# One table set for Exp and Ln, diagonals written by ScalarE, and smaller rings, in a fused attention and Mamba kernel

## The chip, the core and the metric

The kernel runs on one core of a Trainium2 chip. The core has TensorE (PE, matrix products), VectorE (DVE), ScalarE (ACT), GpSimd (POOL) and SyncE (SP, which here only issues transfers), 16 DMA engines, an on-chip memory of 128 partitions (SBUF) and an accumulator memory of 128 partitions x 8 banks of 512 floats (PSUM). Each engine runs its own list of instructions in order; semaphores order the lists. The metric is device time in microseconds (us), the median over runs.

## The reference, cut to what matters

Two layers on x of 8 batches x 1024 rows x 512 columns, all in float32. The first is a linear attention with a modulated output; the second, below, is a Mamba block on rows picked by `perm`. Only the second is touched by the change, apart from where its weights are prepared.

```python
h = layernorm(x) * (1 + scale) + shift;  h = h[:, perm]
xm, z = split(h @ W_in)                       # 1024 channels each
xm = silu(conv1d(xm, 4 taps) + conv_b)
dtr, Bm, Cm = split(xm @ W_xp)                # 64, 16, 16 columns
dt = softplus(dtr @ W_dt + b_dt)              # log(1 + exp(.))
# over time t, with 16 states s per channel d:
#   hst = hst * exp(dt_t * A) + dt_t * x_t * B_t;   y = sum_s hst * C_t
y = (y + xm * D_param) * silu(z)
out = x + gate * (y @ W_out)[:, inv_perm]
```

All indices of `perm` lie below 512 here, so 512 rows are computed for each batch (the path `first_chunk`; the other path, `both_chunks`, does not run).

## The kernel before, in words

The first layer takes the first third of the span. The second is one run of eight **turns**, one for each batch. A turn has 128 steps n, and 32 **units** of four steps. A unit U is one state s for half of the channels: four blocks of 128 channels x 512 times. For each step n (N counted through all turns):

- ScalarE writes exp(dt * A) of a block into one of three PSUM banks (`decays`, L1673), three steps ahead of VectorE; with three banks it can go no further ahead, so it waits for scan N - 3.
- VectorE runs the recurrence over the 512 times of one block in one instruction (`scan`, L2029).
- GpSimd has written the input dt * x * B of the whole unit before (`inputs`, L1866), into a ring of four units; it may write unit U when TensorE has read unit U - 4.
- TensorE turns the finished unit tile by tile (`states_turned`, L1435) into one of two PSUM banks, tile t at step 4U + t.
- Tiles 0 to 2 of a unit are multiplied by C and added to the sum by VectorE (`add_states`, L2047), one step behind. Tile 3 is multiplied by C on ScalarE (`scale_state`, L1689), and added to the sum in SBUF by an accumulating DMA that GpSimd issues (`pool_state`, L1904); these DMAs follow one another. For the last four units of all (`DIRECT`) VectorE adds all four tiles, and for tile 3 it first waits until every one of these DMAs has landed.

All other work of a turn is laid between these steps by hand: tables such as `Y_AT`, `INIT_AT` and `W_AT` name the step at which TensorE does something, and lists in `turn` of each engine name the step for the others. What matters for the change, with the steps:

- **Softplus** of dt, once for each half of the channels. ScalarE: Relu and Abs of each block (`split_dt`), then one Exp over 128x2048 (`exp_dt`, L1653, steps 12 and 98) and one Ln over 128x2048 (`log_dt`, L1658, steps 16 and 101). The second is for the next turn. Turn 7 has no step-98 or step-101 work.
- **Silu** on ScalarE: of xm of the next turn (`silu_x`, L1620, steps 43, 61, 74, 79) and of z (`silu_z`, L1631, step 2 for the turn before, and step 105; in turn 7 steps 66 and 78).
- A function needs its table set in ScalarE. Nothing in the source names one; the instruction ACT_TABLE_LOAD stands in the trace where the set was changed.
- **D's part of the sum**: TensorE multiplies x by a diagonal matrix of D (`x_turned`, L1430, steps `INIT_AT`), and ScalarE copies the product into the sum (`start_sum`, L1663). The eight diagonals are written by VectorE at the start of the second layer (L2187), and TensorE waits for all eight before anything else.
- **Normalizing the next batch's rows**: GpSimd gathers them at unit 3, VectorE takes moments at step 10 (L358, L363, L365), GpSimd takes the root at unit 5 (`rows_rsqrt`, L351), just ahead of `inputs` of that unit, and VectorE makes the shift at step 13 (`rows_shift`, L371), which ScalarE uses at step 15.
- **The first layer's last product** for a later batch is spread over the turns: SP loads a 128-row tile `h_in` into a ring of three (at units `H_IN_AT`; 32 and more, or below 0, are in the neighbouring turn), each load waiting for the product three before it; TensorE multiplies it at steps `W_AT` (`project_w`, L1399).

Ahead of turn 0 ScalarE does in `first_chunk` what it does for later batches within turns, Softplus of the first half included.

Of the kernel before, what the change touches and what calls it, by code (L numbers as in the profile page):

```python
# [8 lines left out]
ALU = mybir.AluOpType  # L9
# [49 lines left out]
SCALED_RING = 2  # L59
DVE_TILES = 3  # L60
LAG = 1
SLOTS = 3
W_RING = 3
W_TURNS = BATCH - 1
# [4 lines left out]
Y_AT = (105, 107, 111, 113, 9, 13, 17, 20)  # L69
INIT_AT = (106, 108, 112, 114, 10, 14, 18, 21)  # L70
H_AT = (15, 19, 22, 23)
OUT_AT = (24, 36, 45, 54)
# [5 lines left out]
ADD_W_AT = (7, 30, 32, 37)  # L78
H_IN_AT = (-1, 2, 5, 7, 24, 27, 30, 31)
W_AT = (7, 11, 89, 101, 106, 110, 121, 130)  # L80
# [113 lines left out]
def tiles_of(U):  # L194
    return DVE_TILES if U < DIRECT else CT


def sums_before(U):

    return DVE_TILES * U + (CT - DVE_TILES) * max(U - DIRECT, 0)  # L200

# [774 lines left out]
def layer1(nc, a, g):  # L976
# [15 lines left out]
    with ExitStack() as ctx:  # L992
# [9 lines left out]
        w_in = sb("w_in", [P, W_IN_RING, KD, P])  # L1002
        d_diag = sb("d_diag", [P, KI, P])
        h_t = sb("h1_t", [P, 2, KD, CHUNK])
# [7 lines left out]
        c_t = sb("c_t", [P, 2, CT, STATE])  # L1012
        scaled = sb("scaled", [P, SCALED_RING, CT - DVE_TILES, 512])
        gate = sb("gate_wide", [P, DIM])
# [67 lines left out]
        def state_read(U, t):  # L1082

            if t < tiles_of(U):
                return summed, sums_before(U) + t + 1
            return state_scaled, (CT - DVE_TILES) * U + t - DVE_TILES + 1

# [280 lines left out]
        def _(pe):  # L1368
            pe.wait_ge(d_ready, KI)

            def norm_turned(place, i):
# [54 lines left out]
            def x_turned(place, j):  # L1426

                out = claimed(pe, place, "init", j)
                for t in range(CT):
                    last = nc.tensor.matmul(out[:, t * P:(t + 1) * P], x_row(place, j)[:, t * P:(t + 1) * P], d_diag[:, j, :], start=True, stop=True)  # L1430
                last.then_inc(fills(place, "init", j), 1)
# [161 lines left out]
        def _(act):  # L1593
# [49 lines left out]
            def split_dt(place, j, positive):  # L1643
# [3 lines left out]
                nc.scalar.activation(dt[:, j // 4, j % 4, :], src[:, :], ACT.Abs, bias=column(g, "L1_cond_b_dt", j)).then_inc(empties(place, "dt", j), 1)  # L1647

            def exp_dt(place, half):
                for j in range(4 * half, 4 * half + 4)[-place.ring:]:  # L1650
                    need(act, *read_by(place, "dt", j))
                part = dt[:, half, :, :]
                nc.scalar.activation(part, part, ACT.Exp, scale=-1.0).then_inc(dt_exp, 1)  # L1653

            def log_dt(place, half):
                need(act, dt_exp, 2 * place.it + half + 1)
                part = dt[:, half, :, :]
                nc.scalar.activation(part, part, ACT.Ln, bias=1.0).then_inc(dt_log, 1)  # L1658

            def start_sum(place, j):  # L1660
# [24 lines left out]
            def scale_state(U, t):  # L1685

                need(act, turned, CT * U + t + 1)
                need(act, *pooled(U - SCALED_RING + 1))
                nc.scalar.activation(scaled[:, U % SCALED_RING, t - DVE_TILES, :], state_banks[t % 2][:, :], ACT.Copy,  # L1689
                                     scale=c_t[:, U // UNITS % 2, t, U % STATE:U % STATE + 1]).then_inc(state_scaled, 1)  # L1690

            def turn(b):
                place, prev, more = PLACES[b], b > 0, b < BATCH - 1
                after = PLACES[b + 1] if more else None
                for n in range(BLOCKS):
# [11 lines left out]
                    if N + 3 < BLOCKS * BATCH:  # L1707
                        decays(N + 3)
                    if 0 <= U < DIRECT and n % 4 >= DVE_TILES:
                        scale_state(U, n % 4)  # L1710
                    for j, at in enumerate((111, 113, 117, 119, 16, 19, 23, 26)):
                        if n == at and (j >= 4 or more):
                            start_sum(place if j >= 4 else after, j)
                    if n == 2 and prev:
                        silu_z(PLACES[b - 1], 1)
                    for j, at in enumerate((5, 6, 10, 11)):
                        if n == at:
                            if j == 0:

                                need(act, inputs_ready, UNITS * b)  # L1720
                            split_dt(place, 4 + j, slots[:, (place.slot + 2) % SLOTS, :, :])
# [4 lines left out]
                    if more:  # L1726
# [5 lines left out]
                        for pair, at in enumerate((43, 61, 74, 79)):  # L1732
                            if n == at:
                                silu_x(after, pair)
                        if n == 88:
                            keep_xd(after)
# [17 lines left out]
                    if n == (105 if more else 66):  # L1754
                        silu_z(place, 0)
                    if n == 78 and not more:
                        silu_z(place, 1)

            def first_chunk():
                place = PLACES[0]  # L1760
                for i in range(KD):
                    norm_modulated(place, i, g.mod_l1[:, 0, :])
                for pair in range(KI // 2):
                    first_tap(place, 2 * pair)
                    first_tap(place, 2 * pair + 1)
                    silu_x(place, pair)
                keep_xd(place)
                keep_c(place)
                for j in range(4):
                    split_dt(place, j, g.rows)  # L1770
                exp_dt(place, 0)
                log_dt(place, 0)
                for j in range(4):
                    start_sum(place, j)
                for N in range(3):
                    decays(N)
                for b in range(BATCH):
                    turn(b)

            def both_chunks():  # L1780
# [3 lines left out]
                def body(b):  # L1784
                    for c in range(CHUNKS):
# [11 lines left out]
                        for half in range(2):  # L1797
# [5 lines left out]
                            exp_dt(place, half)  # L1803
                            log_dt(place, half)
                        for j in range(KI):
                            start_sum(place, j)
                        for k in range(BLOCKS):
                            decays_on(it, k)
# [10 lines left out]
        def _(pool):  # L1819
# [80 lines left out]
            def pool_state(U):  # L1900

                need(pool, state_scaled, (CT - DVE_TILES) * (U + 1))
                need(pool, *pooled(U))
                nc.gpsimd.dma_start(acc[:, U // STATE % 2, DVE_TILES:, :], scaled[:, U % SCALED_RING, :, :], accum_op=ALU.add).then_inc(state_pooled, DMA)  # L1904

# [76 lines left out]
        def _(dve):  # L1982
# [77 lines left out]
            def add_states(U, t):  # L2060
# [4 lines left out]
                else:  # L2065
                    need(dve, summed, sums_before(U - 1) + min(t, tiles_of(U - 1) - 1) + 1)
                if t >= DVE_TILES:
                    need(dve, *pooled(DIRECT))
# [143 lines left out]
```

## Time and profile before

| what | us |
|---|---|
| median of 3 runs | 3135.99 (3134.64 to 3136.06) |
| the profiled execution | 3136.52 |
| its span, first to last instruction | 3134.7 |
| busy PE / DVE / ACT / POOL in the span | 2724.0 / 2404.3 / 1615.8 / 1868.2 |
| first scan of turn 0 starts at | 1086.78 |
| from the scan behind step 16 of turn 2 to that of turn 3 | 253.36 |

Busy time is the sum of the instructions of an engine; a group's row in the profile also tells how long the engine sat idle just before its instructions and what ended that. In a timeline row the first two numbers are start and duration in us, then engine, line, operation, and in brackets the idle time before and what ended it.

### The profile page before, as it was taken

The page shows a single profiled execution, that of the slowest core. Times are in us where ns is not written, and L with a number is a line of the kernel's source. Part 1 is how long each engine was busy: PE and PEld are TensorE (multiplying, and loading weights), DVE is VectorE, ACT ScalarE, POOL GpSimd, SP SyncE. Part 2 cuts the span into 40 slices and gives each one's busy share as a digit, 9 for nine tenths or more (in the row PEclk, how much of TensorE's full clock was granted, in tenths as well). Part 3 has the DMA queues.
Part 4 walks back from the last instruction along what each step waited for, and adds up shares of the span by engine and source line. Part 5 has one row for each costly group of instructions (what it writes and reads, how often), then busy time and mean ns, then how long its engine had stood idle before and what let it go on. Part 6 is the DMA issues. An engine that isn't in the chain of part 4 may idle for free. (4 is left out here: it accounts for less than half of the span.)

```text
span 3134.7 us, 32596 instructions
## 1 busy us (share of the span) xinstructions
PE 2724.0 (87%) x11066; PEld 1530.8 (49%) x11066; DVE 2404.3 (77%) x3090; ACT 1615.8 (52%) x2336; POOL 1868.2 (60%) x821
## 2 busy tenths in 40 slices
PE   7999999999999777988978888887897897888974
PEld 3556466456555344554544454444454454445542
DVE  3455445455544499989999999989998999999993
ACT  1222123223322466775775766776676577577550
POOL 0112111212113186887897898798799798789892
PEclk9999999999999778989989989999999998998976
DMA  6012022212215344454664664565566466456563
GB/s 207 7 54 74 27 101 88 88 54 89 85 65 164 107 96 99 108 118 114 142 154 104 152 152 105 140 157 112 128 158 132 105 157 142 111 139 144 146 136 72
DMA packets 261595, 355.28 MB, mean 113 GB/s; under 512 B 21597, under 2 KB 115937, under 8 KB 261434
## 3 DMA queue, kind: packets, MB, share of 16 engines
q1 hardware_dynamic: 202200, 246.46, 25.6%
q0 software_dynamic: 55680, 105.93, 19.6%
q8 instruction: 84, 1.38, 0.2%
q10 hardware_dynamic: 3554, 0.88, 0.1%
q14 instruction: 77, 0.63, 0.1%
HBM read 215.56 MB, written 71.58 MB: 92 GB/s over the span
## 5 line engine op out<-in xcount | busy, mean ns | idle before, releaser
L1866 POOL TENSOR_TENSOR hs<-slots,b_wide 128x2048 f32<-128x2048 f32 x256 | 1227.3, 4806 | 322.0 <-PE bank L1435 244.5
L2029 DVE TENSOR_TENSOR_SCAN hs<-bank,hs 128x512 f32<-128x512 f32 x1024 | 1219.7, 1208 | 48.5 <-ACT bank L1673 43.9
L1673 ACT ACTIVATE bank<-dt,decay 128x512 f32<-128x512 f32 x1024 | 700.4, 692 | 570.3 <-DVE hs L2029 568.9
L1435 PE MATMUL bank<-ident,hs 128*128 128x128 f32 x4096 | 681.1, 294 | 310.4 <-DVE acc L2047 240.8
L1435 PEld LDWEIGHTS bank<-ident,hs 128*128 128x128 f32 x4096 | 507.1, 150 | 848.0 <-DVE acc L2047 319.5
L2047 DVE SCALAR_TENSOR_TENSOR acc<-bank,c_t,acc 128x512 f32<-128x512 f32 x772 | 560.9, 727 | 62.7 <-PE bank L1435 60.6
L1388 PE MATMUL bank<-h_t,w_in 128*128 128x512 f32 x1024 | 509.3, 604 | 1.0 <-ACT h_t L1600 1.0
L1904 POOL DMA_DIRECT2D acc<-scaled x252 | 270.3, 1073 | 31.5 <-DMA acc<-scaled 19.3
L1483 PE MATMUL bank<-w_y,zs 128*128 128x512 f32 x512 | 253.0, 600 | 0.8 <-DVE zs L2148 0.8
L1399 PE MATMUL bank<-w_out,h_in 128*128 128x512 f32 x448 | 234.2, 649 | 1.3 <-ACT dt L1647 1.3
L711 PE MATMUL bank<-z_t,w_k 128*128 128x512 f32 x512 | 221.2, 592 | 0.9 <-ACT z_t L810 0.9
L711 PE MATMUL bank<-rows,z_t 128*128 128x512 f32 x512 | 221.1, 592 | 0.0
L711 PE MATMUL bank<-w_v,z_t 128*128 128x512 f32 x512 | 221.0, 592 | 0.0
L1388 PEld LDWEIGHTS bank<-h_t,w_in 128*128 128x128 f32 x1024 | 169.7, 194 | 82.6 <-issue 82.6
L868 POOL TENSOR_TENSOR x_rs<-x_var,mhalf 128x8 f32<-128x8 f32 x7 | 11.5, 1647 | 330.8 <-DVE x_var L298 330.8
L1689 ACT ACTIVATE scaled<-bank,c_t 128x512 f32<-128x512 f32 x252 | 169.7, 674 | 50.1 <-PE bank L1435 40.8
L873 POOL TENSOR_TENSOR qy<-qy,q_top 128x512 f32<-128x512 f32 x64 | 68.8, 1075 | 185.8 <-DVE q_top L945 185.8
L861 POOL TENSOR_TENSOR y_rs<-y_var,mhalf 128x8 f32<-128x8 f32 x8 | 15.9, 1992 | 254.6 <-DVE y_var L298 254.6
L813 ACT ACTIVATE k_t<-k_t,k_top 128x1024 f32<-128x1024 f32 x32 | 36.8, 1149 | 250.0 <-DVE k_top L915 250.0
L1997 DVE SCALAR_TENSOR_TENSOR slots<-bank,taps,slots 128x511 f32<-128x511 f32 (+2 forms) x192 | 142.1, 740 | 22.4 <-ACT slots L1613 19.9
L711 PEld LDWEIGHTS bank<-w_v,z_t 128*128 128x128 f32 x512 | 97.3, 190 | 122.5 <-issue 122.5
L711 PEld LDWEIGHTS bank<-z_t,w_k 128*128 128x128 f32 x512 | 96.7, 190 | 119.8 <-issue 118.6
(160 smaller groups left out, 3171.3 us busy)
## 6 DMA issues: line engine op xcount, KB each, us to landing
b_wide<-b_rows SPq DMA_DIRECT2D x256, 256.0 KB, 3.6
acc<-scaled POOLq DMA_DIRECT2D x252, 256.0 KB, 4.9
w_in<-in_L_cond_W_in SPq DMA_DIRECT2D x128, 256.0 KB, 3.3
z<-in_x SPq DMA_DIRECT2D x8, 2048.0 KB, 8.8
res<-in_x SPq DMA_DIRECT2D x8, 2048.0 KB, 9.7
h_tiles<-h_t SPq DMA_DIRECT2D x56, 256.0 KB, 3.4
h_in<-h_tiles SPq DMA_DIRECT2D x56, 256.0 KB, 4.8
x_rows<-w_part POOLq DMA_DIRECT2D x28, 512.0 KB, 8.9
```

Of the source, the lines that this page charges most:

```text
L711: last = nc.tensor.matmul(out[:, :], stationary(k), moving(k), start=(k == 0), stop=(k == blocks - 1))
L1388: last = nc.tensor.matmul(work_bank(place, stage, m)[:, :], w_in[:, m % W_IN_RING, k, :], h_t[:, place.par, k, :], start=(k == 0), stop=(k ...
L1399: last = nc.tensor.matmul(work_bank(place, "W", i)[:, :], h_in[:, w % W_RING, k, :], g.w_out[:, k, :], start=(k == 0), stop=(k == KD - 1))
L1435: last = nc.tensor.transpose(bank[:, j * P:(j + 1) * P], hs[:, slot, j, t * P:(t + 1) * P], ident[:, :])
L1483: last = nc.tensor.matmul(work_bank(place, "out", t)[:, :], zs[:, j, t * P:(t + 1) * P], w_y[:, j, :], start=(j == 0), stop=(j == KI - 1))
L1673: nc.scalar.activation(decay_banks[N % 3][:, :], dt[:, H % 2, j, :], ACT.Exp, scale=g.decay[:, 4 * (H % 2) + j, s:s + 1]).then_inc(da_read ...
L1689: nc.scalar.activation(scaled[:, U % SCALED_RING, t - DVE_TILES, :], state_banks[t % 2][:, :], ACT.Copy, scale=c_t[:, U // UNITS % 2, t, U ...
L1866: nc.gpsimd.tensor_tensor(hs[:, U % RING, :, :], slots[:, H % SLOTS, :, :], b_wide[:, U % B_RING, :].unsqueeze(1).to_broadcast([P, 4, CHUNK]),
L1904: nc.gpsimd.dma_start(acc[:, U // STATE % 2, DVE_TILES:, :], scaled[:, U % SCALED_RING, :, :], accum_op=ALU.add).then_inc(state_pooled, DMA)
L1997: nc.vector.scalar_tensor_tensor(row[:, back:], bank[:, 0:CHUNK - back], w, row[:, back:], ALU.mult, ALU.add).then_inc(empties(place, "xm" ...
L2029: nc.vector.tensor_tensor_scan(block, decay_banks[N % 3][:, :], block, 0.0, ALU.mult, ALU.add).then_inc(scanned, 1)
L2047: nc.vector.scalar_tensor_tensor(part, state_banks[t % 2][:, :], scale, part, ALU.mult, ALU.add).then_inc(summed, 1)
```

## The change

- `preload_act_table_set("natural_log_exp_and_others")` is called behind each `silu_x` and each `silu_z` of the turns: 5 times in turn 0, 6 in each of turns 1 to 6, 3 in turn 7. `first_chunk` itself has no such call.
- `d_diag` has two places in place of eight. ScalarE writes diagonal j into place j % 2 (`diagonal`, an activation Copy of the identity with a scale per partition) at steps `DIAG_AT`, and ahead of turn 0 for 0 to 5. TensorE waits in `x_turned` for diagonal j alone. VectorE's eight writes and TensorE's wait at the start of the layer are gone.
- `scaled` has room for two tiles in each place of its ring. How many of a unit's tiles go to VectorE is now asked of `tiles_of(U)`, which gives 2 from state `THREE_TILES` on; `THREE_TILES` is 16 and states run from 0 to 15, so it gives 3 as before, and 4 from `DIRECT` on. For the last four units VectorE now waits for all accumulating DMAs from tile 2 on, not from tile 3 on.
- `h_in` has a ring of two in place of three, and its loads stand at other units.

```diff
-DVE_TILES = 3
+THREE_TILES = 16
-W_RING = 3
+DIAG_RING = 2
+W_RING = 2
+DIAG_AT = (100, 103, 112, 114, 120, 122, 17, 20)
-H_IN_AT = (-1, 2, 5, 7, 24, 27, 30, 31)
+H_IN_AT = (3, 5, 7, 8, 27, 30, 31, 32)
 def tiles_of(U):
-    return DVE_TILES if U < DIRECT else CT
+    if U >= DIRECT:
+        return CT
+    return 3 if U % STATE < THREE_TILES else 2
...
-        d_diag = sb("d_diag", [P, KI, P])
+        d_diag = sb("d_diag", [P, DIAG_RING, P])
-        scaled = sb("scaled", [P, SCALED_RING, CT - DVE_TILES, 512])
+        scaled = sb("scaled", [P, SCALED_RING, 2, 512])
... tensor
-            pe.wait_ge(d_ready, KI)
             def x_turned(place, j):
                 out = claimed(pe, place, "init", j)
+                need(pe, d_ready, KI * place.it + j + 1)
... scalar
+            def exp_and_log_tables():
+                nc.scalar.preload_act_table_set("natural_log_exp_and_others")
+            def diagonal(j):
+                nc.scalar.activation(d_diag[:, j % DIAG_RING, :], ident[:, :], ACT.Copy, scale=column(g, "L1_cond_D_param", j)).then_inc(d_ready, 1)
... scalar, turn, behind start_sum of the step
+                    for j, at in enumerate(DIAG_AT):
+                        if n == at:
+                            if more or j >= 6:
+                                diagonal(j)
                     if n == 2 and prev:
                         silu_z(PLACES[b - 1], 1)
+                        exp_and_log_tables()
...
                                 silu_x(after, pair)
+                                exp_and_log_tables()
...
                     if n == (105 if more else 66):
                         silu_z(place, 0)
+                        exp_and_log_tables()
                     if n == 78 and not more:
                         silu_z(place, 1)
+                        exp_and_log_tables()
... scalar, first_chunk
+                for j in range(DIAG_RING):
+                    diagonal(j)
...
                 for j in range(4):
                     start_sum(place, j)
+                    diagonal(j + DIAG_RING)
... vector, add_states
-                if t >= DVE_TILES:
+                if U >= DIRECT and t >= 2:
                     need(dve, *pooled(DIRECT))
... vector, start of the layer
-            for j in range(KI):
-                nc.vector.tensor_scalar(d_diag[:, j, :], ident[:, :], column(g, "L1_cond_D_param", j), None, ALU.mult).then_inc(d_ready, 1)
-            dve.wait_ge(d_ready, KI)
```

## Rows read from the trace of the kernel before

**Rows 1.** Groups of VectorE by line and shape, whole span: the scan.
```profile
L2029 DVE TENSOR_TENSOR_SCAN hs<-bank,hs 128x512 f32<-128x512 f32 x1024 | 1219.7, 1208 | 48.5 <-ACT bank L1673 43.9 <-POOL hs L1866 4.7
```

**Rows 2.** Groups of ScalarE by line and shape, whole span: table loads, a 128x128 activation.
```profile
L1673 ACT ACT_TABLE_LOAD x60 | 77.0, 1283 | 1.0
...
L1620 ACT ACT_TABLE_LOAD x28 | 35.9, 1283 | 0.5
...
L1658 ACT ACT_TABLE_LOAD x16 | 20.5, 1283 | 0.3
L1631 ACT ACT_TABLE_LOAD x16 | 20.5, 1283 | 0.3
...
L459 ACT ACTIVATE a_exp<-a_raw 128x128 f32<-128x128 f32 x1 | 0.3, 309 | 3.6 <-DMA idx_row<-in_itok_S 3.6
```

**Rows 3.** Timeline of VectorE: the scan behind Ln of step 16, turns 0 to 7.
```profile
1129.59 2.34 DVE L2029 TENSOR_TENSOR_SCAN hs<-bank,hs 128x512 f32<-128x512 f32 x2 [3.44 <-ACT bank L1673]
...
1379.04 1.22 DVE L2029 TENSOR_TENSOR_SCAN hs<-bank,hs 128x512 f32<-128x512 f32 x1 [2.24 <-ACT bank L1673]
...
1632.17 2.34 DVE L2029 TENSOR_TENSOR_SCAN hs<-bank,hs 128x512 f32<-128x512 f32 x2 [1.69 <-ACT bank L1673]
...
1885.53 2.34 DVE L2029 TENSOR_TENSOR_SCAN hs<-bank,hs 128x512 f32<-128x512 f32 x2 [1.77 <-ACT bank L1673]
...
2138.84 2.34 DVE L2029 TENSOR_TENSOR_SCAN hs<-bank,hs 128x512 f32<-128x512 f32 x2 [0.45 <-ACT bank L1673]
...
2393.01 2.34 DVE L2029 TENSOR_TENSOR_SCAN hs<-bank,hs 128x512 f32<-128x512 f32 x2 [1.23 <-ACT bank L1673]
...
2646.36 2.34 DVE L2029 TENSOR_TENSOR_SCAN hs<-bank,hs 128x512 f32<-128x512 f32 x2 [1.69 <-ACT bank L1673]
...
2888.87 2.34 DVE L2029 TENSOR_TENSOR_SCAN hs<-bank,hs 128x512 f32<-128x512 f32 x2 [0.60 <-ACT bank L1673]
```

**Rows 4.** Timeline of VectorE: scans behind steps 101, 105 (turns 0, 6), 2 (turn 1).
```profile
1289.14 1.22 DVE L2029 TENSOR_TENSOR_SCAN hs<-bank,hs 128x512 f32<-128x512 f32 x1 [1.34 <-ACT bank L1673]
...
1297.26 1.22 DVE L2029 TENSOR_TENSOR_SCAN hs<-bank,hs 128x512 f32<-128x512 f32 x1 [1.23 <-ACT bank L1673]
...
1343.32 1.22 DVE L2029 TENSOR_TENSOR_SCAN hs<-bank,hs 128x512 f32<-128x512 f32 x1 [0.69 <-ACT bank L1673]
...
2806.43 1.22 DVE L2029 TENSOR_TENSOR_SCAN hs<-bank,hs 128x512 f32<-128x512 f32 x1 [1.35 <-ACT bank L1673]
...
2814.55 1.22 DVE L2029 TENSOR_TENSOR_SCAN hs<-bank,hs 128x512 f32<-128x512 f32 x1 [1.23 <-ACT bank L1673]
```

**Rows 5.** Timeline of GpSimd and VectorE: start of turn 1, then turns 2 to 3.
```profile
1360.04 1.04 POOL L351 TENSOR_TENSOR rs<-var,mhalf 128x4 f32<-128x4 f32 x1 [1.84 <-DVE var L365]
...
1784.30 4.52 POOL L1866 TENSOR_TENSOR hs<-slots,b_wide 128x2048 f32<-128x2048 f32 x1 [1.12 <-PE bank L1435]
...
1866.97 5.12 POOL L1866 TENSOR_TENSOR hs<-slots,b_wide 128x2048 f32<-128x2048 f32 x1
1867.64 4.48 DVE L371 SCALAR_TENSOR_TENSOR shift<-mv,rs 128x4 f32<-128x4 f32 x1 [1.03 <-POOL rs L351]
...
1875.22 4.54 POOL L1866 TENSOR_TENSOR hs<-slots,b_wide 128x2048 f32<-128x2048 f32 x1 [0.93 <-PE bank L1435]
```

**Rows 6.** Timeline at the start of the second layer: VectorE and TensorE.
```profile
1019.67 1.66 DVE L2187 TENSOR_SCALAR d_diag<-ident,cols 128x128 f32<-128x128 f32 x8 [0.33 <-PEq L556]
...
1077.59 2.08 PE L1430 MATMUL bank<-d_diag,slots 128*128 128x128 f32 x8 [5.84 <-ACT acc L1663]
...
1079.81 2.29 DVE L2021 TENSOR_TENSOR slots<-dt,slots 128x2048 f32<-128x2048 f32 x1 [0.41 <-PE bank L1430]
```

**Rows 7.** Timeline of VectorE: tiles 2 and 3 of the first of the last four units.
```profile
3059.96 0.72 DVE L2047 SCALAR_TENSOR_TENSOR acc<-bank,c_t,acc 128x512 f32<-128x512 f32 x1
...
3062.25 0.75 DVE L2047 SCALAR_TENSOR_TENSOR acc<-bank,c_t,acc 128x512 f32<-128x512 f32 x1 [0.44 <-issue]
```

**Rows 8.** DMA issues: size of each, median us from issue to landing.
```profile
h_in<-h_tiles SPq DMA_DIRECT2D x56, 256.0 KB, 4.8
```

More of the change, by code:

```diff
@@ L194, in tiles_of, with scaled_before @@
 def tiles_of(U):
-    return DVE_TILES if U < DIRECT else CT
+    if U >= DIRECT:
+        return CT
+    return 3 if U % STATE < THREE_TILES else 2
+TILES_BEFORE = [0, *itertools.accumulate(tiles_of(U) for U in range(BATCH * UNITS))]
 def sums_before(U):
-    return DVE_TILES * U + (CT - DVE_TILES) * max(U - DIRECT, 0)
+    return TILES_BEFORE[U]
+def scaled_before(U):
+    return CT * U - TILES_BEFORE[U]
 def need(eng, semaphore, value):
@@ L1085, in state_read @@
                 return summed, sums_before(U) + t + 1
-            return state_scaled, (CT - DVE_TILES) * U + t - DVE_TILES + 1
+            return state_scaled, scaled_before(U) + t - tiles_of(U) + 1
         def pooled(U):
@@ L1428, in x_turned @@
                 out = claimed(pe, place, "init", j)
+                need(pe, d_ready, KI * place.it + j + 1)
                 for t in range(CT):
-                    last = nc.tensor.matmul(out[:, t * P:(t + 1) * P], x_row(place, j)[:, t * P:(t + 1) * P], d_diag[:, j, :], start=True, stop=True)
+                    last = nc.tensor.matmul(out[:, t * P:(t + 1) * P], x_row(place, j)[:, t * P:(t + 1) * P], d_diag[:, j % DIAG_RING, :], start=True, stop=True)
                 last.then_inc(fills(place, "init", j), 1)
@@ L1688, in scale_state @@
                 need(act, *pooled(U - SCALED_RING + 1))
-                nc.scalar.activation(scaled[:, U % SCALED_RING, t - DVE_TILES, :], state_banks[t % 2][:, :], ACT.Copy,
+                nc.scalar.activation(scaled[:, U % SCALED_RING, t - tiles_of(U), :], state_banks[t % 2][:, :], ACT.Copy,
                                      scale=c_t[:, U // UNITS % 2, t, U % STATE:U % STATE + 1]).then_inc(state_scaled, 1)
@@ L1708, in turn @@
                         decays(N + 3)
-                    if 0 <= U < DIRECT and n % 4 >= DVE_TILES:
+                    if 0 <= U < DIRECT and n % 4 >= tiles_of(U):
                         scale_state(U, n % 4)
@@ L1804, in body @@
                             log_dt(place, half)
+                        for j in range(DIAG_RING):
+                            diagonal(j)
                         for j in range(KI):
                             start_sum(place, j)
+                            if j + DIAG_RING < KI:
+                                diagonal(j + DIAG_RING)
                         for k in range(BLOCKS):
@@ L1900, in pool_state @@
             def pool_state(U):
-                need(pool, state_scaled, (CT - DVE_TILES) * (U + 1))
+                need(pool, state_scaled, scaled_before(U + 1))
                 need(pool, *pooled(U))
-                nc.gpsimd.dma_start(acc[:, U // STATE % 2, DVE_TILES:, :], scaled[:, U % SCALED_RING, :, :], accum_op=ALU.add).then_inc(state_pooled, DMA)
+                n = tiles_of(U)
+                if U % STATE == THREE_TILES and U % STATE > 0:
+                    need(pool, summed, sums_before(U))
+                nc.gpsimd.dma_start(acc[:, U // STATE % 2, n:, :], scaled[:, U % SCALED_RING, 0:CT - n, :], accum_op=ALU.add).then_inc(state_pooled, DMA)
             def turn(b):
```

## The prediction

> **What bounds the kernel now.** I read the groups of VectorE first, then its timeline for gaps, then for each gap the timeline of the engine it names, and last GpSimd's. The chain of waits follows only the last microseconds here, so it says little on the turns. In the turns VectorE is the bound: its 1024 scans take 1219.7 us, and in front of all of them it sat idle for only 48.5 us, 43.9 of it behind ScalarE's exp bank [rows 1]. So what ScalarE can give is a part of these 43.9 us. ScalarE is only three banks ahead; whatever holds it for longer than VectorE needs for three steps becomes a gap.
>
> The gaps repeat with the turn, one turn being 253.4 us from a scan behind Ln to the next [rows 3]. Behind the Ln of step 16 a scan waits 3.44, 2.24, 1.69, 1.77, 0.45, 1.23, 1.69 and 0.60 us in turns 0 to 7 [rows 3]. Behind the Ln of step 101 it waits 1.34 or 1.35, and behind the Silu of step 105 1.23, in each of turns 0 to 6, seven such pairs, of which the first and the last are shown [rows 4].
>
> GpSimd is the second bound, and only around the start of a turn. In turn 2 it waits for TensorE at 1784.30, and then not again until 1875.22 in turn 3 [rows 5]; in between it works without a stop that another engine could shorten, or waits for its own DMAs. In that stretch it makes `rs`. VectorE's shift, 128x4 elements, waits 1.03 us for it and then takes 4.48 us: it ends at 1872.12, just as GpSimd's `inputs` (1866.97 + 5.12 = 1872.09) ends [rows 5]. So at step 13 VectorE's time is given by GpSimd. The starts of turns 2 to 6 look like this one (in turn 2 VectorE comes just behind `rs` and is held by `inputs` alone); in turn 1 it is GpSimd that waits, 1.84 us, for VectorE's variance [rows 5].
>
> **The table sets.** Before: 60 + 28 + 16 + 16 = 120 loads of 1283 ns [rows 2]. After: one in front of each of 44 Silu instructions of the turns and one behind, where a load stood before too; what goes are the loads in front of Ln, and of the first Exp behind it, wherever the new set is in. Turn 0's step 16 lies ahead of the first of the new calls, so both loads stay there. That leaves Ln of step 101 in turns 0 to 6 and of step 16 in turns 1 to 7: 14 x 2 x 1283 ns = 35.9 us of ScalarE. Each place is 2.57 us shorter, more than any gap there.
> - Step 16, turns 1 to 7: 2.24 + 1.69 + 1.77 + 0.45 + 1.23 + 1.69 + 0.60 = 9.67 us, all gained: behind it GpSimd soon waits for TensorE again (0.93 us at 1875.22 [rows 5]), so it is not late next; TensorE and ScalarE, held up with it, come earlier too.
> - Steps 101 and 105: 1.34 goes. Of the 1.23 the Silu with its two loads leaves what it makes where ScalarE had caught up before, 0.69 in step 2 [rows 4]: 1.34 + 0.54 = 1.88 for each of turns 0 to 6. VectorE then comes 1.88 us earlier to step 13 of the next turn, where in turns 2 to 6 GpSimd's clock counts: the five savings of turns 1 to 5 end as a longer wait for `rs`. Turn 0's counts (in turn 1 GpSimd waits for VectorE), and turn 6's too, since turn 7 has no shift: 2 x 1.88 = 3.76 us.
>
> Here a rule speaks against the change. The trace shows 16 loads in front of Ln and reloads behind it [rows 2], so the placement before did not use one set for Exp and Ln. The Trainium skill ("ScalarE activation tables: per-element evaluation and per-set limits", section "Table sets in the compiler and the runtime") says that the back end places loads by the greedy longest run; by that an Exp, Ln, Exp run would have had one set already, and the trace doesn't agree. If such a pass still places its own loads and ignores the call, the third rival below is what comes.
>
> **The diagonals.** 64 activations of 128x128. The nearest row is 309 ns for one of that shape [rows 2]. With a scale per partition and its semaphore it may take more; as bounds I set 0.2 and twice the row, 0.6, and take the row: some 2.5 us of ScalarE per turn, against 5.1 us given back in most turns. At steps 100 and 103 they cost 0.62 of the 2.57 won, which still covers the gap. The one of step 17 stands behind the late `decays`; in turn 0, where nothing is won, it delays the next: +0.3 us. TensorE's new wait is covered, since each diagonal stands at or ahead of its step on ScalarE's list, and TensorE starts on unit U only behind scan 4U + 3, while ScalarE is ahead of the scans; if that cover went, TensorE's turned units behind it would wait, and VectorE's sums with them, some 0.3 us a time.
>
> **The start of the layer.** VectorE's eight writes, 1.66 us, stood between the normalized rows and TensorE's first work [rows 6]: -1.7 us. But ahead of turn 0 diagonals 2 and 3 are written behind the Ln, so `x_turned` of block 2 moves behind it too. Block 3 alone took 2.08 us there, and VectorE's product waited 0.41 us for it [rows 6]; one more such block gives up to +2.1 us. Net +0.4, with bounds of -1.7 (the block hides) and +0.5.
>
> **The end.** For unit 252 tile 2 now waits for the last accumulating DMA, which tile 3 waited for until 3062.25. Tile 2 stood at 3059.96; between them lay one add and one scan, 3062.25 - 0.44 - 3059.96 = 1.85 us [rows 7]. These now come behind the wait: +1.85 us, all on the path, since VectorE works without a gap from there to its last add. The bounds are 0 (the DMA lands earlier) and 2.3.
>
> **The smaller rings.** `scaled` keeps one tile a unit, so its DMAs are the same. For `h_in` the shortest way from the product that frees a place (steps 8, 12, 90, 102, 107, 111, 122, 131) to the one that uses it is 8 steps, 102 to 110; a step is 253.4 / 128 = 1.98 us, so 16 us against 4.8 us to land [rows 8]. SP's other loads behind a waiting `h_in` are three units ahead of use. I cost both at nothing, within 1 us a turn if SP is held longer than I think.
>
> **Sum.** -9.67 - 3.76 + 0.3 + 0.4 + 1.85 = -10.9 us on the profiled execution of 3136.5 us (span 3134.7 and 1.8 around it): 3125.6. The median of the runs is 0.5 us lower, so 3125.
>
> **Rivals.**
> 1. *GpSimd doesn't hold the turn's start.* Then the five savings count as well: 5 x 1.88 = 9.4 us, 3116 us. For it: in turn 1 the wait is the other way round. Against: in turn 3 the shift ends with GpSimd's instruction, and GpSimd had waited for nobody for over 80 us.
> 2. *The gap is only passed on.* The step-16 gap is followed at once by TensorE's other work (products of the first layer and of the dt), and it might take the gap's place; then only turns 0 and 6 and the layer's ends are left: -3.76 + 0.3 + 0.4 + 1.85 = -1.2, 3135 us. For it: TensorE also makes VectorE wait at places in these steps. Against: TensorE's wait there was itself for ScalarE's late copies.
> 3. *The call doesn't keep the set*: a load is still put in front of each first Exp, now a third load beside each Silu, and Ln's stay. It would show at steps 43 and 79 in seven turns, step 2 in turns 1, 2 and 7, step 105 in turns 0 and 6, and twice in turn 7, at 1.28 us each: (14 + 3 + 2 + 2) x 1.283 = 26.9, with the layer's start and end (+2.25) and turn 0's 0.3: 3165 us. It decides as soon as one more load than two stands at a Silu. For it: the trace shows nothing of such a call. Against: in [rows 2] no load stands at the lines of Relu, Abs and the copies, so a set is kept as long as it serves.
>
> **How the numbers follow.** The forecast has 0.58, rival 1 0.22, rival 2 0.14, rival 3 0.06. The forecast's own range is 3119 to 3130: its low end takes the layer's start at -1.7 and the end at 0 (3121) and 2 us of small waits behind the step-16 gaps that go as well; its high end has 5 us of new small ones, from the diagonals and the `h_in` loads. To leave no more than 2 in 10 out, the range is 3114 to 3132, which takes in rival 1. From about 0.2%, or 6.3 us, a measurement of this kernel can tell a difference: faster than 3129.7 is rival 1 and most of the forecast, 0.76; within 0.2% rival 2 and the rest, 0.17; slower is rival 3 and a little, 0.07.
>
> **What would show it.** In the profile after: 92 table loads in the layers in place of 120 in the groups of [rows 2], 44 of them in front of a Silu and 44 behind, two in `first_chunk` and two at turn 0's step 16; no gap behind Ln except 3.4 to 3.8 us in turn 0; 0.69 behind step 105. The shift of turns 3 to 6 waits about 2.9 us for `rs` in place of 1.0 if GpSimd holds it, and about 1.0 if rival 1 is right. The scan-to-scan distance of [rows 3] falls from 253.4 to about 251.7. Tile 2 of unit 252 waits about 2.3 us. The forecast is wrong if VectorE's gaps behind Ln stay, if new ones appear before `x_turned`, or if the products of `h_in` wait.

## The result, and the profile after

The changed kernel takes **3118.0 us** (median of 6 runs, 3114.5 to 3123.2) against 3135.3 us (6 runs, 3131.8 to 3136.3) on the same chip: a ratio of 0.995, 95% interval 0.9937 to 0.9963. That is 17.3 us faster, in the predicted direction and range (3114 to 3132), 7 us below the predicted time and 1 us below the forecast's own range (3119 to 3130). The profiled execution took 3116.66 us with a span of 3114.8; the span before was 3134.7, so the two profiles that are compared below lie 19.9 us apart.

The groups of ScalarE after, by line (busy us, mean ns of one, idle time just before and what ended it), which answer to [rows 2]:

```profile
L1706 ACT ACTIVATE scaled<-bank,c_t 128x512 f32<-128x512 f32 x252 | 170.1, 675 | 66.8 <-PE bank L1445 34.5 <-DMA acc<-scaled 30.1 <-issue 2.0
L1660 ACT ACT_TABLE_LOAD x44 | 56.5, 1283 | 0.8
...
L1630 ACT ACT_TABLE_LOAD x28 | 35.9, 1283 | 0.5
...
L1675 ACT ACTIVATE d_diag<-ident,cols 128x128 f32<-128x128 f32 x64 | 25.5, 400 | 9.4 <-PEq L567 9.4
...
L1641 ACT ACT_TABLE_LOAD x16 | 20.5, 1283 | 0.3
...
L1671 ACT ACT_TABLE_LOAD x2 | 2.6, 1283 | 0.0
L1690 ACT ACT_TABLE_LOAD x2 | 2.6, 1283 | 0.0
```

44 + 28 + 16 + 2 + 2 = 92 loads in place of 120. The pair L1671 and L1690 is `first_chunk` and turn 0's step 16. A diagonal took 400 ns, where the prediction took the 309 of its nearest row. The first line, `scale_state`, has 30.1 us behind the accumulating DMA, and this turns out to matter. It had 9.2 in the profile before:

```profile
L1689 ACT ACTIVATE scaled<-bank,c_t 128x512 f32<-128x512 f32 x252 | 169.7, 674 | 50.1 <-PE bank L1435 40.8 <-DMA acc<-scaled 9.2
```

VectorE's groups after, which answer to [rows 1]:

```profile
L2065 DVE TENSOR_TENSOR_SCAN hs<-bank,hs 128x512 f32<-128x512 f32 x1024 | 1218.3, 1207 | 22.3 <-ACT bank L1690 17.7 <-POOL hs L1898 4.7
L2083 DVE SCALAR_TENSOR_TENSOR acc<-bank,c_t,acc 128x512 f32<-128x512 f32 x772 | 561.0, 727 | 67.3 <-PE bank L1445 63.9 <-issue 2.2
...
L376 DVE TENSOR_SCALAR var<-mv 128x4 f32<-128x4 f32 x8 | 10.1, 1260 | 0.3
```

ScalarE's 43.9 us in front of the scans are 17.7. The variance, the last line, took 5.7 us in all before:

```profile
L365 DVE TENSOR_SCALAR var<-mv 128x4 f32<-128x4 f32 x8 | 5.7, 714 | 0.3
```

The timeline of VectorE: the one gap behind Ln that is left (turn 0, which answers to the first of [rows 3]); then, from step 127 of turn 1 to step 13 of turn 2, three places where the turn is held (step 127 is ScalarE's, where it scales tile 3 of the last unit but one; VectorE is then behind the third scan of turn 2); last, the wait at the end that answers to [rows 7]:

```profile
1127.50 1.22 DVE L2065 TENSOR_TENSOR_SCAN hs<-bank,hs 128x512 f32<-128x512 f32 x1 [3.43 <-ACT bank L1690]
...
1575.89 0.75 DVE L2083 SCALAR_TENSOR_TENSOR acc<-bank,c_t,acc 128x512 f32<-128x512 f32 x1 [2.23 <-PE bank L1445]
...
1598.44 1.06 DVE L376 TENSOR_SCALAR var<-mv 128x4 f32<-128x4 f32 x1
...
1605.20 4.47 DVE L382 SCALAR_TENSOR_TENSOR shift<-mv,rs 128x4 f32<-128x4 f32 x1 [1.05 <-POOL rs L362]
...
3041.45 0.75 DVE L2083 SCALAR_TENSOR_TENSOR acc<-bank,c_t,acc 128x512 f32<-128x512 f32 x1 [2.24 <-issue]
```

The first of the three places in the lists of ScalarE and TensorE: `scale_state` waits for the accumulating DMA, TensorE for the bank that `scale_state` reads, and VectorE's sum at 1575.89 for TensorE:

```profile
1573.93 0.69 ACT L1706 ACTIVATE scaled<-bank,c_t 128x512 f32<-128x512 f32 x1 [4.20 <-DMA acc<-scaled]
```
```profile
1574.67 3.14 PE L1445 MATMUL bank<-ident,hs 128*128 128x128 f32 x12 [4.04 <-ACT scaled L1706]
```

And GpSimd in the stretch of [rows 5]; between the first and the last of these it waits for no other engine, only twice, 1.6 and 1.7 us, for its own accumulating DMAs:

```profile
1774.16 4.54 POOL L1898 TENSOR_TENSOR hs<-slots,b_wide 128x2048 f32<-128x2048 f32 x1 [1.15 <-PE bank L1445]
...
1856.80 5.12 POOL L1898 TENSOR_TENSOR hs<-slots,b_wide 128x2048 f32<-128x2048 f32 x1
...
1864.60 4.56 POOL L1898 TENSOR_TENSOR hs<-slots,b_wide 128x2048 f32<-128x2048 f32 x1 [0.47 <-PE bank L1445]
```

The start of the layer after, which answers to [rows 6]: TensorE's `x_turned` of blocks 2 and 3, and VectorE's product that waits for it:

```profile
1073.85 3.75 PE L1440 MATMUL bank<-d_diag,slots 128*128 128x128 f32 x16 [7.38 <-ACT d_diag L1675]
```
```profile
1077.74 2.29 DVE L2057 TENSOR_TENSOR slots<-dt,slots 128x2048 f32<-128x2048 f32 x1 [2.48 <-PE bank L1440]
```

In GpSimd's stretch, from the first `inputs` to the second it took 1856.80 - 1774.16 = 82.64 us, against 1866.97 - 1784.30 = 82.67 before. The same stretch takes 82.4 to 84.0 us into turns 2 to 6 before and 82.5 to 83.6 after: what the other engines gained did not shorten it.

**Where the 19.9 us came from.** Setting the start of each of the 1024 scans against the same scan before gives the gain at any step. The terms of the prediction, in us gained:

| stretch | predicted | measured |
|---|---|---|
| to the first scan | -0.4 | +2.07 |
| turn 0, steps 16 to 32 (diagonal ahead of `decays`) | -0.3 | -0.27 |
| turn 0, steps 32 to 80 | 0 | +1.86 |
| steps 96 to 112, seven turns | +13.16 | +16.16 (2.25 to 2.57 each) |
| step 112 to the next step 16, into turns 2 to 6 | -9.40 | -11.32 (1.67 to 3.69 each) |
| the same, into turns 1 and 7 | 0 | +1.51 - 0.94 |
| steps 16 to 32, turns 1 to 7 | +9.67 | +12.05 |
| tile 2 of unit 252 | -1.85 | -1.79 |
| behind the last scan | 0 | +0.85 |
| the rest | 0 | -0.28 |
| sum | +10.88 | +19.90 |

### The profile page after: what moved, and what is told of

Its sections match the earlier page's. It is cut to its first block and busy times, and to the rows that moved or that the text cites. A ratio compares the mean times of both kernels' runs of the same rounds, so it can differ in the third digit from the quotient of the medians.

```text
span 3114.8 us, 32688 instructions
## 1 busy us (share of the span) xinstructions
PE 2706.7 (87%) x11066; PEld 1518.7 (49%) x11066; DVE 2405.6 (77%) x3082; ACT 1595.2 (51%) x2372; POOL 1868.6 (60%) x821
## 5 line engine op out<-in xcount | busy, mean ns | idle before, releaser
L2065 DVE TENSOR_TENSOR_SCAN hs<-bank,hs 128x512 f32<-128x512 f32 x1024 | 1218.3, 1207 | 22.3 <-ACT bank L1690 17.7
L1690 ACT ACTIVATE bank<-dt,decay 128x512 f32<-128x512 f32 x1024 | 700.6, 693 | 561.7 <-DVE hs L2065 559.7
L1940 POOL DMA_DIRECT2D acc<-scaled x252 | 267.8, 1063 | 30.4 <-DMA acc<-scaled 22.8
```

Source lines behind the costliest of these rows:

```text
L1690: nc.scalar.activation(decay_banks[N % 3][:, :], dt[:, H % 2, j, :], ACT.Exp, scale=g.decay[:, 4 * (H % 2) + j, s:s + 1]).then_inc(da_read ...
L1940: nc.gpsimd.dma_start(acc[:, U // STATE % 2, n:, :], scaled[:, U % SCALED_RING, 0:CT - n, :], accum_op=ALU.add).then_inc(state_pooled, DMA)
L2065: nc.vector.tensor_tensor_scan(block, decay_banks[N % 3][:, :], block, 0.0, ALU.mult, ALU.add).then_inc(scanned, 1)
```

## The experiments

Each is timed against the kernel before on its own chip; the gains below are differences to that median (3135.06 for 1, 2 and 4, 3134.65 for 3, 5, 7 and 10, 3132.93 for 6, 8, 9 and 11).

**1. The table calls alone.**

```diff
+exp_and_log_tables()   # behind each silu_x and silu_z of the turns; nothing else of the change
```

> The kernel before with the calls that load the common set behind each Silu of the turns, and nothing else of the change. Theory (the gaps behind Ln go, those of steps 101 and 105 in turns 1 to 5 are given back in the turn): 14 Ln places lose 2.57 us each on ScalarE, VectorE gets 9.67 us at step 16 and 3.76 at turns 0 and 6, so 13.4 us faster than before, up to 17 if TensorE's waits of turn 0 shrink as they did in the changed kernel. If the five savings are kept (the prediction's first rival): 13.4 + 9.4 = 22.8 us faster. If the gap is only passed on (second rival): 3.8 us faster. If the step-127 wait of TensorE that the changed kernel shows in turns 1 to 5 (1.3 to 2.2 us) comes from the tables alone, it stands here too; if it comes from the diagonals on ScalarE, it doesn't.

3120.4 us, ratio 0.9953 (0.9940 to 0.9967): 14.7 us faster, as the theory said, and far from 22.8 and 3.8. TensorE's wait at step 127 is there without any diagonal on ScalarE, and with the diagonals alone (experiment 2) it is not, so it comes from the tables. In turn 1:

```profile
1577.01 0.75 DVE L2054 SCALAR_TENSOR_TENSOR acc<-bank,c_t,acc 128x512 f32<-128x512 f32 x1 [1.69 <-PE bank L1435]
```

**2. The diagonals alone.**

```diff
+DIAG_AT = (100, 103, 112, 114, 120, 122, 17, 20)
+need(pe, d_ready, KI * place.it + j + 1)
-for j in range(KI): nc.vector.tensor_scalar(d_diag[:, j, :], ...)
```

> The kernel before with the diagonals alone moved to ScalarE (a ring of two), the old table loads left. Theory: the layer starts 1.66 us earlier for the writes that are gone, some 1.85 more if TensorE's first products run at its upper clock there as in the changed kernel, and 2.07 us come back at the first x_turned: 1 to 2 us faster ahead of turn 0. In the turns 8 x 0.40 us of ScalarE with no table load to pay for them: the gaps behind Ln of step 101 grow by up to 0.80 us a turn, 0 to 6 us in all. Together between 2 us faster and 4 us slower. If the diagonals are what gave the changed kernel its unforeseen gain (rival), 6 us faster or more.

3133.4 us, ratio 0.9995 (0.9986 to 1.0004): 1.7 us faster, within what was expected, and not the rival's 6. In each of turns 0 to 6 it loses 0.26 to 0.57 us from step 96 to 112, 3.6 in all, where ScalarE has the old loads and the diagonals to do. Against this stand a gain of 1.8 us in turn 0, steps 32 to 80, and one at the start; the changed kernel has both, and there the tables pay for the diagonals in the turns. The gain at the start is read from the windows of TensorE (length, busy us and instructions, granted clock as a share of full speed, share of the DMA engines, GB/s). The 10 us in which TensorE starts the second layer, first in the kernel before, then with the diagonals alone:

```profile
1020.00:1030.00 10.00, 6.66 (x20) 0.53 0.61 171
```
```profile
1020.00:1030.00 10.00, 9.04 (x27) 0.91 0.67 187
```

With VectorE's writes in front, TensorE had waited 5.71 us and then ran mostly at the lower of its two levels (1.2 GHz) in this window. Without them it had waited 4.04 us, and ran mostly at the upper one (2.4 GHz). The products with which it starts, in the same order of kernels:

```profile
1022.38 3.67 PE L1375 MATMUL bank<-ident,rows 128*128 128x128 f32 x16 [5.71 <-issue]
```
```profile
1018.55 3.56 PE L1375 MATMUL bank<-ident,rows 128*128 128x128 f32 x16 [4.04 <-issue]
```

The other kernels pair in the same way: the tables alone and the remainder alone keep the writes, waited 5.7 us and have 0.57 and 0.52; the changed kernel waited 4.04 us and has 0.83.

**3. The remainder alone.**

```diff
-W_RING = 3
+W_RING = 2
-H_IN_AT = (-1, 2, 5, 7, 24, 27, 30, 31)
+H_IN_AT = (3, 5, 7, 8, 27, 30, 31, 32)
-if t >= DVE_TILES:
+if U >= DIRECT and t >= 2:
```

The doubled places of `scaled` are not in it: beside VectorE's eight diagonals they do not fit into SBUF, where `w_part` needs 8192 bytes of a partition and finds 6496. In the changed kernel the ring of two diagonals frees 6 x 128 x 4 = 3072 bytes, which is room enough.

> The kernel before with two places for h_in, its loads later, and tile 2 of the last units waiting for the accumulating DMA; nothing else of the change. Theory: 1.85 us slower at the end, the loads at nothing: 1 to 3 us slower than before. Rival (the smaller ring or SP's new order holds something): 4 us slower or more, with TensorE waiting at the products of h_in.

3137.8 us, ratio 1.0008 (0.9999 to 1.0017): the interval reaches from no change to 5 us slower, and its median, 3.1 us, stands just above the 1 to 3 of the theory. The profile has the wait of the end, and the products of `h_in` wait as little as before (1.3 us in all):

```profile
L1399 PE MATMUL bank<-w_out,h_in 128*128 128x512 f32 x448 | 231.4, 642 | 1.3 <-ACT dt L1647 1.3
```
```profile
3062.47 0.75 DVE L2047 SCALAR_TENSOR_TENSOR acc<-bank,c_t,acc 128x512 f32<-128x512 f32 x1 [2.23 <-issue]
```

The three parts together give 14.7 + 1.7 - 3.1 = 13.3 of the 17.3 us; the intervals of the parts are 2.8 to 4.2 us to each side, so no interaction is shown.

**4 and 5. Less work for GpSimd, in the changed kernel and in the one before.**

```diff
 if s == 28:
-    add_dt(2 * b + 2)
+    need(pool, dt_log, 2 * b + 3)
+    pool.sem_inc(dt_ready, 1)
```

> The changed kernel; GpSimd's add_dt at its unit 28 is left out (the positive part of the softplus is not added for the first half of the batches 1 to 7; it only passes the signal on), so some 4.5 us of GpSimd's work go in each of turns 0 to 6, in the stretch where it waits for no other engine. Theory (GpSimd holds VectorE's step 13 in turns 2 to 6): the shift no longer waits for rs or its lock is shorter, and the turns 1 to 5 keep more of what ScalarE's steps 101 and 105 saved: 8 to 25 us faster than the changed kernel, with the wait of the shift for rs (0.93 to 1.46 us) near zero. Rival (the savings are given back at step 127 by the accumulating DMA and the banks, and GpSimd's stretch is not what counts at the shift): within 3 us of the changed kernel.

> The kernel before with GpSimd's add_dt at its unit 28 left out, as it was left out of the changed kernel (the positive part of the softplus is not added for the first half of the batches 1 to 7). Theory: the change's savings at steps 101 and 105 of turns 1 to 5 are lost to GpSimd, so without this work the change is worth more: the difference between this kernel and the changed one without it (3102.3 us) is 17.3 us, the change's measured gain, plus up to 5 x 1.88 = 9.4, so 24 to 28 us, and this kernel takes 3126 to 3130. Rival: the 15.7 us that the changed kernel won by leaving this work out are GpSimd's own cost and have nothing to do with the change; then this kernel wins the same and takes 3119 to 3120.

The changed kernel goes to 3102.3 us, 15.7 below its time in the first comparison. The same omission in the kernel before gives 3133.5 us, ratio 0.9994 (0.9985 to 1.0003): 1.1 us faster, with an interval from 0.9 us slower to 4.7 faster. So 7 instructions of 5.4 us on GpSimd cost little before the change and 15.7 us after it, and with them gone the change is worth 32.8 - 1.1 = 31.7 us in place of 17.3. That is more than the 24 to 28 expected, and the 3133.5 us lie above the 3126 to 3130 expected for this kernel. From step 112 to the next step 16, turns 2 to 6 take 71.6 to 72.6 us in the changed kernel and 69.0 to 69.4 without this work, 14.0 us less in all; in the kernel before they take 68.9 to 70.7 and 67.8 to 69.6, 4.9 less. GpSimd's stretch in the changed kernel without this work, where it took 82.64 us, is 1850.25 - 1770.30 = 79.95:

```profile
1770.30 4.54 POOL L1898 TENSOR_TENSOR hs<-slots,b_wide 128x2048 f32<-128x2048 f32 x1 [1.13 <-PE bank L1445]
...
1784.97 4.52 POOL L1898 TENSOR_TENSOR hs<-slots,b_wide 128x2048 f32<-128x2048 f32 x1 [1.92 <-PE bank L1445]
...
1850.25 5.10 POOL L1898 TENSOR_TENSOR hs<-slots,b_wide 128x2048 f32<-128x2048 f32 x1
```

One part of the expectation failed: the wait for `rs` did not go to zero, it stayed at 0.95 to 1.45 us, since GpSimd is still the last to come there, only sooner.

**6. Four places for the scaled tiles.**

```diff
-SCALED_RING = 2                     # places of two tiles
+SCALED_RING = 4                     # places of one tile
```

> The changed kernel with four places of one tile for scaled in place of two places of two tiles, so that ScalarE's scale_state waits for the accumulating DMA of three units earlier, not of one. Open is whether the waits of 1.3 to 2.2 us that VectorE's sums have at step 127 of turns 1 to 5 take the savings of steps 101 and 105, or only show that GpSimd holds the turn. Theory (GpSimd holds): ScalarE's 29.7 us behind the accumulating DMA and these waits shrink, the variance and the shift wait that much longer, and the time stays within 3 us of the changed kernel's 3118. Rival (the waits cost by themselves): 5 x 1.65 = 8 us faster, 3110.

3115.2 us, ratio 0.9946 (0.9933 to 0.9960): 17.8 us faster than before, where the changed kernel has 17.3. ScalarE's wait behind the accumulating DMA and the waits of step 127 are gone, and the savings are lost all the same, now in the variance of step 10. VectorE's group, its timeline at step 10 of turn 2, and GpSimd's instruction at that time:

```profile
L376 DVE TENSOR_SCALAR var<-mv 128x4 f32<-128x4 f32 x8 | 18.3, 2288 | 0.3
```
```profile
1592.78 0.38 DVE L374 BATCH_NORM_AGGREGATE mv<-raw 128x2 f32<-128x6 f32 x4
1593.19 2.91 DVE L376 TENSOR_SCALAR var<-mv 128x4 f32<-128x4 f32 x1
...
1601.73 4.48 DVE L382 SCALAR_TENSOR_TENSOR shift<-mv,rs 128x4 f32<-128x4 f32 x1 [0.98 <-POOL rs L362]
```
```profile
1591.18 4.89 POOL L1898 TENSOR_TENSOR hs<-slots,b_wide 128x2048 f32<-128x2048 f32 x1
...
1601.06 5.12 POOL L1898 TENSOR_TENSOR hs<-slots,b_wide 128x2048 f32<-128x2048 f32 x1
```

The variance takes 0.17 us when nothing is in its way; here it ends at 1596.10, as GpSimd's `inputs` does (1591.18 + 4.89 = 1596.07), and the shift ends at 1606.21 with the next one (1606.18). So step 127, the variance and the shift are one hold at three places, and GpSimd's clock sets it.

**7 and 8. The shift on ScalarE, in the changed kernel and in the one before.**

```diff
-if n == 13: rows_shift(nc, g, b + 1)                     # VectorE
+nc.scalar.activation(nmean, mv[:, :, 0], Copy, scale=-1.0)            # ScalarE, step 15
+for t in range(4): nc.scalar.activation(shift[:, t], nmean[:, t], Copy, scale=rs[:, t])
```

> The changed kernel with the shift of the row norm (128x4) made by five small activations of ScalarE at step 15 in place of VectorE's instruction at step 13. Theory: VectorE no longer waits for rs (0.93 to 1.46 us) nor stands until GpSimd's inputs ends (4.47 to 4.50 us) in turns 2 to 6; 5 x 5.5 = 27 us at most, less what GpSimd then hands on elsewhere: 8 to 25 us faster than the changed kernel. Rival (GpSimd's work is what bounds the start of the turn, the shift is only where it shows): VectorE waits as long elsewhere, at TensorE's banks or for hs, and the kernel is within 4 us of the changed one.

> The kernel before with the shift of the row norm on ScalarE, as in the run on the changed kernel that it made 20 us faster. Theory: here too VectorE stood for 5 x 4.47 us in the shift and 4.2 us in front of it, but with GpSimd less of a bound (leaving out its addition brought only 1.1 us here): 15 to 24 us faster than before, 3111 to 3120. Rival: ScalarE's five small activations, 1.6 us, stand ahead of the Ln of step 16 with its two table loads, and that gap grows by 1.6 us in turns 1 to 7: 11 us less, 3122 to 3131.

Changed: 3098.0 us, ratio 0.9883 (0.9867 to 0.9898), 36.7 us faster than before and 20 faster than the change alone. Before: 3112.6 us, ratio 0.9935 (0.9922 to 0.9949), 20.4 us faster. Moving the instruction out of GpSimd's way was worth as much as the whole change or more (the intervals of 20.4 and 17.3 overlap), and the two add up (17.3 + 20.4 = 37.7 against 36.7). Both sides of the second expectation are in the profile: the stretch into turns 2 to 6 falls from 68.9 to 70.7 us to 63.5 to 64.7, and the stretch behind the Ln loses 1.2 to 1.7 us in each of turns 1 to 6, as the five activations (0.19 + 0.85 us, and their place) stand ahead of it. GpSimd's hold moves in part elsewhere: in the changed kernel TensorE's banks cost VectorE 8.6 to 9.6 us in the stretches into turns 4 to 6, 5.9 to 6.4 before the move.

**9. Softplus in one expression.**

```diff
-activation(positive, bank, Relu, bias=b_dt); activation(dt, bank, Abs, bias=b_dt)
-activation(dt, dt, Exp, scale=-1.0)
+activation(dt, bank, Exp, bias=b_dt)
 activation(dt, dt, Ln, bias=1.0)
-dt += positive                                           # GpSimd; VectorE ahead of turn 0
```

> The changed kernel with softplus as Ln(1 + Exp(x)) straight from the bank: 64 activations less on ScalarE, and none of the additions of the positive part, two of some 4.5 us a turn on GpSimd and one of 2.3 us on VectorE ahead of turn 0. Theory (GpSimd's stretch sets the turn's start): the 15.7 us of the run that left out one of the two additions, the 2.3 us ahead of turn 0, and little for the other addition, which stands behind the shift: 18 to 25 us faster than the changed kernel, 3093 to 3100 us. Rival: the other addition counts as much as the first, 30 us or more, below 3088.

3094.1 us, ratio 0.9879 (0.9864 to 0.9894): 38.8 us faster than before, 21.5 more than the change alone, within the 18 to 25. The parts are not those of the expectation. In the profiles, 24.2 us apart, 6.1 us lie ahead of turn 0, where 2.3 were expected (the first scan is 8.21 us earlier than before, 2.07 in the changed kernel); steps 96 to 112 gain 3.6, where ScalarE has fewer activations; and the stretches into turns 2 to 6 gain 13.0, where the omission of the one addition gave 14.0. The other addition (4.97 us), behind the shift, is worth nothing to be seen: only work in front of the held place counted here. This form overflows for x above 88, which these inputs don't reach; the other form has no such limit.

**10 and 11. Everything together.** The changed kernel, with shift and variance on ScalarE, softplus in one expression, the common set also loaded ahead of turn 0, and tile 2 of the end free again; then the same with four places for `scaled`.

> A version meant to beat both: the changed kernel with shift and variance of the row norm on ScalarE; softplus as Ln(1 + Exp(x)) straight from the bank, one activation for two and no positive part for GpSimd and VectorE to add; the common table set also loaded ahead of turn 0; tile 2 of the end waiting no more. Theory: 15.7 us of the one add_dt left out, 10 to 25 of the shift, 3.4 of turn 0's step 16, 2 to 5 of the layer's start, 1.7 of the end: 30 to 50 us faster than the changed kernel, 3068 to 3088 us. Rival (VectorE is bounded by TensorE's banks from there on): 3090 to 3102.

> The version with everything together (3053.0 us), with four places of one tile for scaled. ScalarE's 5.2 us behind the accumulating DMA go. Theory: VectorE is bound by its own work and TensorE's banks there, so within 2 us of 3053. Rival: what is left of TensorE's waits (47 us in front of VectorE's sums) comes from late scale_state, and it is 4 us faster or more.

**3053.0 us**, ratio 0.9737 (0.9723 to 0.9750), 81.6 us faster than before: 65 below the changed kernel where 30 to 50 were added up for it. The stretch from step 112 into turns 2 to 6 now takes 63.0 to 63.1 us, 66.7 to 70.0 with the shift alone moved and 69.2 to 69.8 with softplus alone. Over the five turns that is 45.1 us less than in the changed kernel, where the shift alone gave 20.1 and softplus alone 13.0. So each of the two had left a hold that the other takes away; how much of the rest is the variance on ScalarE, which was not run alone, is not shown. What is left in VectorE's groups:

```profile
L2070 DVE TENSOR_TENSOR_SCAN hs<-bank,hs 128x512 f32<-128x512 f32 x1024 | 1225.6, 1216 | 22.8 <-ACT bank L1697 17.8 <-POOL hs L1909 4.7
L2088 DVE SCALAR_TENSOR_TENSOR acc<-bank,c_t,acc 128x512 f32<-128x512 f32 x772 | 567.3, 735 | 51.4 <-PE bank L1455 47.0 <-issue 2.3
```

The ring of four changes nothing there: 3052.9 us, ratio 0.9743 (0.9730 to 0.9757). ScalarE's 5.2 us go, and VectorE's sums still wait 48.3 us for TensorE: the rival of the last expectation is out.

## Why the prediction was right, and where its sizes were off

- **The loads.** 92 as predicted, no third load at a Silu, and no Ln load but the two named. The third rival is out: the call keeps its set.
- **Step 16.** The seven gaps went, 9.67 us, and were kept: the second rival (passed on) would have left 3.8 us for the tables alone, which gave 14.7. The stretch brought 12.05, since TensorE's waits beside the gap (5.3 us in the seven turns before, 4.2 after) shrank too and the rest of these steps took 27.5 to 27.8 us a turn in place of 27.7 to 27.9. The distance from the scan behind step 16 of turn 2 to that of turn 3 fell from 253.36 to 250.56 us, where 251.7 was said.
- **Steps 101 and 105.** The prediction took 1.88 us a turn, leaving 0.69 of the 2.57 for step 2. Measured were 2.25 to 2.57; what was thought to remain behind step 105 is a wait of 0.66 us for TensorE's bank (1289.53), and step 2 has its 0.68 to 1.32 still.
- **GpSimd holds turns 2 to 6.** The measured time lies nearer to the first rival's 3116 than to the forecast's 3125, and by the time alone the rival would win. The runs show the forecast's mechanism: the savings of turns 1 to 5 were lost there (11.3 us of 11.6), an omission on GpSimd alone gave them back, and the same omission in the kernel before gave little. What failed is the sign by which it was to be seen. "The shift of turns 3 to 6 waits about 2.9 us for `rs`" did not come: it waited 0.93 to 1.46. GpSimd's lateness reached VectorE earlier, at step 127 (1.31 to 2.23 us in turns 1, 2, 3 and 5, none in turn 4) through the accumulating DMA, ScalarE's `scale_state` and TensorE's bank, and in the variance, which took 0.17 to 1.53 us before and 0.95 to 1.96 after. Experiment 6 moved it all into the variance with the time unchanged. The prediction counted turn 6's saving whole, since turn 7 has no shift; a wait of 1.69 us at step 127 stands there too, and that stretch lost 0.94 us, while with the four places of experiment 6 it gained 1.11. By the wait for `rs` alone, too, one would have taken the first rival for true.
- **The start of the layer** was mis-sized: +0.4 us of cost predicted, 2.07 gained. The writes (1.66) and `x_turned` of block 2 behind its diagonal were as costed: VectorE's product waits 2.48 us for it in place of 0.41, 2.07 more. Some 0.43 is the first layer, which ended that much sooner; the change does nothing there, and that end differs by up to 3.2 us between the profiles. What the prediction did not have is TensorE's clock: 4.04 us of idle time in place of 5.71, and the higher granted clock behind it, as in experiment 2. It is worth some 2.05 us, which is what is left of the 67.72 us from the normalized rows to the first scan, 69.36 before: 1.64 less, though 1.66 went and 2.07 came. The four other kernels with VectorE's writes take 69.3 to 69.5 us there, the four others with the diagonals on ScalarE and the same softplus 67.7 to 67.8.
- **Turn 0** gained 1.86 us more from step 32 to 80, in the profiles with the diagonals on ScalarE and not with the tables alone. A wait of 0.99 us behind TensorE at 1158.64 is gone there; the granted clock from 1140 to 1160 is 0.83 in place of 0.74. Why the clock differs there stays open.
- **The diagonals** took 400 ns, inside the bounds of 0.2 and 0.6. In turn 0 the scan behind the next exponential waited 0.16 us (1128.88), and the stretch took 0.27 us longer, which was costed at 0.3. The **end** cost 1.79 where 1.85 was said, and the **smaller rings** nothing that the products of `h_in` show.
- **The size.** The profiles lie 9.0 us further apart than the 10.9 forecast, the medians 7. Three terms were each some 2 us short, all on the same side: the start (2.5, the first layer's 0.4 included), turn 0 (1.9) and step 16 (2.4); steps 101 and 105 add 1.1 net of what was given back, and the other terms 1.1 together. So the mechanism was right and the sizes were not: the measured time is outside the forecast's own range, and that the stated range took it in is owed to its low end, which was set to take in the first rival.

## What to carry to other kernels

A gap that an engine takes off the bound is kept only up to the next place where another engine's clock counts: look for the engine that waits for no other over a whole stretch, and count what is saved ahead of it as lost. Its hold need not show as a wait; a variance that takes 3.4 us in one turn and 0.17 in another is a wait written as a duration, and moving such a small instruction, the shift, to an engine that isn't in the way was worth as much here as taking 28 table loads off ScalarE. To tell where a saving goes, take work from the suspected holder in both versions: here that was worth 1 us in the one and 16 in the other.

## What the runs showed of the hardware

- Exp and Ln share a set when it is loaded by name: 1283 ns for the load, and none of the 14 places behind it has another. The trace before shows 16 loads in front of Ln, so without the call they did not share one.
- A 128x4 instruction of VectorE that reads and writes only SBUF stood still while GpSimd's 128x2048 product ran: 4.47 to 4.50 us for the shift in turns 2 to 6 of the changed kernel, up to 3.38 us for the variance. In every profile, a shift or a variance that was lengthened ended 0.02 to 0.04 us behind such a product. The scans and sums beside it, which read a PSUM bank, have means of 1.21 and 0.73 us. The Trainium skill ("SBUF — State Buffer", section "Who interferes with whom") says that a VectorE instruction in a mode with two ports, or one with two SBUF inputs beside a GpSimd instruction that reads SBUF, and GpSimd's block one another for a whole instruction, by order of issue. The traces agree for the shift, which has two SBUF inputs; the variance has one, and no run shows the mode in which it ran. On ScalarE the same shift took 0.19 + 0.85 us.
- TensorE's granted clock in the 10 us at the start of the second layer was 0.83 to 0.91 where it had idled 4.04 us ahead of them and 0.52 to 0.57 where it had idled 5.7 us (the kernels before and after and experiments 1 to 3), some 2 us of the second layer's start. With everything together it was 0.71, also behind 4.03 us.
